# Moving the gated biases, splitting the combine around the transposes, and reordering the last expert loads

### What is the reference?

```python
logits = xf @ Wr + br
topk_logits, topk_idx = jax.lax.top_k(logits, TOP_K)      # TOP_K = 2
gates = jax.nn.softmax(topk_logits, axis=1)
combine = jnp.zeros((T, E)).at[jnp.arange(T)[:, None], topk_idx].add(gates)
out = jnp.zeros((T, W2.shape[-1]))
for e in range(E):                                        # E = 64
    h = jax.nn.relu(xf @ W1[e] + b1[e])                   # 256 -> 512
    y = h @ W2[e] + b2[e]                                 # 512 -> 256
    out = out + combine[:, e:e + 1] * y
```

### What does the change do?

The gated biases come ahead of the first `rows_T`, and the warming products there go from 15 to 2. From the second unit on, `combine` of the unit before is issued in two parts, two node tiles ahead of `hidden_T` and three behind it, and `rows_T` of the next unit comes behind them. ScalarE takes the relu ahead of the next unit's row copy, and VectorE adds the bias ahead of making the one-hot matrix. SyncE issues the overflow unit's four loads of first matrices, which wait for that slot's `hidden` only, ahead of its four loads of second matrices.

```diff
-WARM = (7, 6, 22, 8, 12, 15)
+WARM = (7, 6, 22, 8, 12, 2)
...
-            def load_expert(e, slot, h):
+            def load_over_w1(e, slot, h):
                 sp.dma_start(w1e(slot, h), f1[:, bass.ds(e, 1), :].rearrange("p a f -> p (a f)")).then_inc(s_w1[slot], 16)
+
+            def load_over_w2(e, slot, h):
                 sp.dma_start(w2e(slot, h), f2[:, bass.ds(e, 1), :].rearrange("p a f -> p (a f)")).then_inc(s_w2[slot], 16)

             sp.wait_ge(s_ovr, 1)
-            sp.wait_ge(s_g2, UNITS - RING + 1)
-            for h in range(PER):
-                e = sp.value_load(oexp[0:1, h:h + 1], min_val=0, max_val=EXPERTS - 1)
-                load_expert(e, UNITS % RING, h)
+            for load, freed in ((load_over_w1, s_g1), (load_over_w2, s_g2)):
+                sp.wait_ge(freed, UNITS - RING + 1)
+                for h in range(PER):
+                    e = sp.value_load(oexp[0:1, h:h + 1], min_val=0, max_val=EXPERTS - 1)
+                    load(e, UNITS % RING, h)
...
             for c in range(MAIN):                                   # ScalarE
+                if c >= 2:
+                    act.wait_ge(s_g2, c - 1)
+                relu(c, c % 2)
                 if c + 1 < MAIN:
                     if c >= 1:
                         act.wait_ge(s_g1, c)
                     copy_rows(c + 1, (c + 1) % 2)
-                if c >= 2:
-                    act.wait_ge(s_g2, c - 1)
-                relu(c, c % 2)
...
                 copy_hidden(c, c % 2)                               # VectorE
-                if c >= 2:
-                    dve.wait_ge(s_cb, c - 1)
-                make_pick(c % 2, slot_tok[:, c:c + 1], slot_gate[:, c:c + 1])
                 if c >= 1:
                     dve.wait_ge(s_hr, c)
                 if c == UNITS:
                     dve.wait_ge(s_b1o, 1)
                 bias_hidden(c, b1T[:, :, c * PER:(c + 1) * PER] if c < UNITS else b1o[:, :, :])
+                if c >= 2:
+                    dve.wait_ge(s_cb, c - 1)
+                make_pick(c % 2, slot_tok[:, c:c + 1], slot_gate[:, c:c + 1])
...
-            def combine(c, par):
-
-                pe.wait_ge(s_pk, c + 1)
-                pe.wait_ge(s_yc, c + 1)
-                for t in range(NT):
+            def combine(c, par, tiles=range(NT)):
+
+                if tiles[0] == 0:
+                    pe.wait_ge(s_pk, c + 1)
+                    pe.wait_ge(s_yc, c + 1)
+                for t in tiles:
                     ins = mm(total(t), pick[:, par, t, :], ys[:, par, :], start=False, stop=False, skip_group_check=True)
-                ins.then_inc(s_cb, 1)
+                if tiles[-1] == NT - 1:
+                    ins.then_inc(s_cb, 1)

             keep_warm(3, WARM[5])
             pe.wait_ge(s_gtc, 1)
-            pe.wait_ge(s_bic, 1)
-            pe.wait_ge(s_ixc, 1)
-            rows_T(0, 0, 0, 16)
             for t in range(NT):
                 ins = mm(total(t), GT[:, t * NP:(t + 1) * NP], fb2s[:, :], start=(t % 2 == 0), stop=False,
                          skip_group_check=True)
             ins.then_inc(s_gb, 1)
+            pe.wait_ge(s_bic, 1)
+            pe.wait_ge(s_ixc, 1)
+            rows_T(0, 0, 0, 16)
+
             for c in range(MAIN):
                 slot, par = c % RING, c % 2
                 pe.wait_ge(s_w1[slot], loads(c) if c < UNITS else loads(c) + 32)
                 pe.wait_ge(s_xtc, c + 1)
                 hidden(par, slot)
                 if c >= 1:
-                    combine(c - 1, (c - 1) % 2)
+                    combine(c - 1, (c - 1) % 2, range(2))
+                hidden_T(c, par)
+                if c >= 1:
+                    combine(c - 1, (c - 1) % 2, range(2, NT))
                 if c + 1 < MAIN:
                     rows_T(c + 1, (c + 1) % 2, (c + 1) % XG, 16 * ((c + 1) // XG + 1))
-                hidden_T(c, par)
                 pe.wait_ge(s_w2[slot], loads(c) if c < UNITS else loads(c) + 32)
                 result(c, par, slot)
```

More of the change, by code:

```diff
@@ L398, in _ @@
                             e = sp.value_load(oexp[0:1, bass.ds(j * PER + h, 1)], min_val=0, max_val=EXPERTS - 1)
-                            load_expert(e, over_slot, h)
+                            load_over_w1(e, over_slot, h)
+                            load_over_w2(e, over_slot, h)
                         sp.nop()
```

### What does the profiler show before the change?

How to read it: one execution, slowest core, us unless ns; L and a number is a source line. 1 busy time by engine, 2 the same in 40 slices (tenths; PEclk the granted TensorE clock), 3 DMA queues, 4 the chain that set the end, 5 groups by cost and what they waited for, 6 DMA issues and landing times.

```text
span 279.6 us, 6524 instructions
## 1 busy us (share of the span) xinstructions
PE 211.1 (76%) x2624; PEld 158.6 (57%) x2625; DVE 129.6 (46%) x354; ACT 77.7 (28%) x149; POOL 42.7 (15%) x65
## 2 busy tenths in 40 slices
PE   0358879687897886979777789777789777789762
PEld 0357668677675865875445556445556445556341
DVE  5899967799047838921204332323332212221212
ACT  0197856787023142101111111111111111111110
POOL 8501212123100003072111110111110100000000
PEclk9999998889999999759999999999999999999997
DMA  5799999400007024052999999999999999999403
GB/s 152 246 417 407 407 407 408 195 0 0 4 0 300 4 94 152 16 190 63 367 385 393 404 407 404 406 409 407 406 404 406 403 410 410 408 410 408 178 0 94
DMA packets 21558, 76.74 MB, mean 274 GB/s; under 512 B 2240, under 2 KB 3014, under 8 KB 21533
## 3 DMA queue, kind: packets, MB, share of 16 engines
q1 hardware_dynamic: 20562, 73.90, 67.8%
q0 software_dynamic: 816, 2.23, 2.6%
q10 hardware_dynamic: 154, 0.26, 0.3%
HBM read 75.08 MB, written 1.30 MB: 273 GB/s over the span
## 4 chain that ended last, share of the span: by engine, by line
PE 59%; DVE 16%; ACT 6%; issue 6%; DMA 6%; SPq 4%; POOL 1%; DVEq 1%; ACTq 0%; POOLq 0%
PE bank L1209 12%; PE bank L1200 10%; PE bank L1185 9%; PE bank L1003 7%; PE bank L1026 7%; DMA w_ring<-in_L_ffn_W 5%; PE bank L1080 4%; DVE nT_xw L916 4%; ACT edge_rows L632 3%; PE bank L1192 3%; DVE onehot_sources L748 2%; PE bank L1052 2%; SPq L383 2%; DVE edge_rows L707 1%; PE bank L1178 1%
## 5 line engine op out<-in xcount | busy, mean ns | idle before, releaser
L922 DVE COPY edge_rows<-bank 128x512 f32<-128x512 f32 x17 | 11.8, 692 | 75.3 <-PE bank L1185 75.3
L1200 PE MATMUL bank<-w_ring,edge_rows 128*32 128x256 f32 x448 | 27.1, 381 | 23.2 <-ACT edge_rows L632 23.2
L1026 PE MATMUL bank<-windows,onehot_sources 125*128 125x40 bf16 x1200 | 35.4, 183 | 8.5 <-issue 5.3
L1209 PE MATMUL bank<-adjacency,windows 128*125 128x256 f32 x170 | 41.2, 390 | 0.6 <-ACT adjacency L636 0.6
L1209 PEld LDWEIGHTS bank<-adjacency,windows 128*125 128x125 f32 x170 | 30.5, 187 | 18.3 <-issue 14.5
L1026 PEld LDWEIGHTS bank<-windows,onehot_sources 125*128 125x128 bf16 x1200 | 33.8, 98 | 11.9 <-issue 7.2
L1200 PEld LDWEIGHTS bank<-w_ring,edge_rows 128*32 128x32 f32 x448 | 15.8, 109 | 30.4 <-issue 25.4
L492 POOL DMA_INDIRECT xn_or_hT<-xf_rows,idx x17 | 17.5, 1029 | 88.0 <-PE bank L1178 79.1
L627 ACT ACTIVATE onehot_sources<-bank 128x256 f32<-128x256 f32 x17 | 6.5, 383 | 76.9 <-PE bank L1178 76.9
L1185 PE MATMUL bank<-w_ring,onehot_sources 128*32 128x512 f32 x224 | 27.0, 593 | 0.2 <-DMA w_ring<-in_L_ffn_W 0.2
L1003 PE MATMUL bank<-ident 128*128 128x128 f32 x152 | 24.4, 326 | 0.0
(11 more groups left out here) (183 smaller groups left out, 248.5 us busy)
## 6 DMA issues: line engine op xcount, KB each, us to landing
w_ring<-in_L_ffn_W SPq DMA_DIRECT2D x52, 1024.0 KB, 18.4
w_ring<-in_L_ffn_W SPq DMA_DIRECT2D x8, 512.0 KB, 15.4
adjacency<-in_L_ffn_W SPq DMA_DIRECT2D x3, 1024.0 KB, 18.5
onehot_sources<-in_L_ffn_W SPq DMA_DIRECT2D x3, 1024.0 KB, 18.2
gnn_parameters<-in_L_ffn_W SPq DMA_DIRECT2D x3, 1024.0 KB, 17.0
nT_xw<-in_L_ffn_W SPq DMA_DIRECT2D x3, 1024.0 KB, 18.5
xf_rows<-xn_or_hT SPq DMA_DIRECT2D x1, 640.0 KB
xs<-in_x SPq DMA_DIRECT2D x1, 560.0 KB
```

The lines of the kernel that those rows point to most:

```text
L1026: ins = mm(ps[buf][:, s * WIN:(s + 1) * WIN], S[:, buf, q, s * 128:(s + 1) * 128], Dw[:, buf, q, k, :], start=(q == 0 and k == 0), stop=(q ...
L1200: ins = mm(ps[3][rows, par * D:(par + 1) * D], hr[:, par, j, rows], w2e(slot, h)[:, j * D:(j + 1) * D], start=(j == 0), stop=(j == 3))
L1209: ins = mm(total(t), pick[:, par, t, :], ys[:, par, :], start=False, stop=False, skip_group_check=True)
```

### What were the times without the change?

| | before |
|---|---|
| time, median of 3 runs (lowest to highest) | 282.3 us (280.23 to 284.7) |
| the profiled execution's own time | 281.33 us |
| its span | 279.6 us |
| TensorE products busy | 211.1 us (76%) |
| VectorE busy | 129.6 us (46%) |
| ScalarE busy | 77.7 us (28%) |
| GpSimd busy | 42.7 us (15%) |
| mean granted TensorE clock | 0.964 |
| bytes moved by DMA | 76.74 MB, mean 274 GB/s |
| one load of two experts' matrices | 1024 KB, about 18.4 us from issue to landing |

### What was expected?

The prediction took the weight loads to set the expert loop's end. Its terms, 0.5 + 1.7 + 6.3 = 8.5 us, less 1.0 us for a lower clock, led to 274.8 us, range 271.5 to 279.0.

### What happened to the run time?

New time over old: 0.9872, so faster.

| | before | after |
|---|---|---|
| time, median (lowest to highest) | 281.85 us, 4 runs (280.23 to 284.7) | 278.97 us, 4 runs (276.58 to 280.56) |
| ratio after to before, 95% interval | | 0.9872 [0.9823, 0.9922] |
| span of the profiled execution | 279.6 us | 278.8 us |
| mean granted TensorE clock in it | 0.964 | 0.933 |
| TensorE products busy | 211.1 us | 217.7 us |

By the ratio the change takes about 3.6 us off (2.2 to 5.0), 1.3%; the two medians lie 2.9 us apart. That is a clear gain, and less than half of the 7.5 us forecast.

The account below looks back on a forecast made before the run.

Parts of the forecast that it names:

- The stream of weights sets the end: Expert loop: weight loads at 407 GB/s need about 10.3 us per unit, TensorE 8.37 us, so the loads bound it.
- little by itself: Split combine in the expert loop: fills TensorE's wait for relu, but TensorE then waits for loads; credited 0.5 us.
- The order's term: Overflow unit: all first matrices land 5.15 us before the last second one, hiding the hidden stage under that load; 6.3 us.
- The forecast unit of about 6.8 us: Expert loop: three of five combine tiles, 1.45 us of 2.42 us, fill the wait, bringing a unit to about 6.8 us.
- The tail: From the loads' end to the last result product, 6.4 us before: 6.3 us saved by hiding the hidden stage under loads.
- The move of the gated biases: Ahead of the first hidden product: 2.35 us leave, releasing the first refill; less 0.6 us for an exposed row copy, 1.7 us.
- The slots freed sooner: Weight ring in the expert loop: the split combine frees slots sooner, credited with 0.5 us.
- The clock at the end: Last units: waiting about 3 us per unit may lower TensorE's clock to the 0.50 level; 1.0 us set against the gain.
- the outcome given the larger chance: Whole kernel: faster by over 2%, chance 0.62; within 2% had 0.34, slower 0.04.

### Why was the prediction right in its direction and too large in its sizes?

**What made the kernel faster.** Two parts of the change together: the overflow unit's first matrices loaded ahead of its second ones, and the combine split so that a unit takes 6.94 us instead of 8.37. Without either of them the gain is gone. With the loads put back to their interleaved order and all else changed the kernel took 284.49 us, 2.6 us more than the kernel before by its ratio of 1.0091 [1.0057, 1.0125]. With the combine put back into one part, and the loads in the new order, it took 282.76 us, ratio 0.9997 [0.9969, 1.0024]. With both it took 278.97 us, ratio 0.9872, and with both beside the old head (fifteen warming products, the gated biases behind the first row transposes) 279.29 us, ratio 0.9872 [0.9812, 0.9932].

In the kernel before, TensorE's pace and the weight stream ended together: TensorE waited 0.23 us for the overflow unit's weights. Bringing the weights earlier then meets a TensorE that is not there yet (264.69 us, some 4 us after they landed). A faster TensorE only waits longer for weights that come last (6.96 us). Behind that long wait the hidden product ran at a granted clock of 0.50, and the path from it to the last result product took 7.65 us, against 5.18 at full clock. So the lower clock took about 2.5 us in the profiled execution with the interleaved loads. Both runs with one part put back kept the changed head. In the one with the new order of loads and the old combine the head made no difference: TensorE reached the overflow unit 145.5 us after the token-table products, as in the kernel before. The split without the new order, beside the old head or at full clock, was not run.

**The stream of weights sets the end.** The forecast was that a faster TensorE would run into the 407 GB/s stream. That is what happened: the late units wait 1.2 to 3.2 us for weights, and the rate stayed at 402 to 410 GB/s. The forecast gave the split "little by itself". That was right, but it priced the split and the order of loads as separate terms. The order's term holds only because the split is there. The forecast unit of about 6.8 us was close: 8.37 less the 1.45 us moved into the wait is 6.92, and 6.94 came out.

**The tail, forecast at 6.3 us.** The mechanism was right, the size too large. Between the end of the stream and the last result product lay 5.6 us before and 0.8 us after, a gain of 4.8 us. Two readings made the term too large. The forecast took the landing of the first matrices, 262.67 us, for the end of the stream; the windows show the stream lasting until about 263.5 us. And it took 5.15 us between the first and the second matrices' landing, where about 4.4 us came out (263.1 and 267.5 us), which leaves 0.8 us of the 5.18 us path uncovered. The stream does not stop at once: its rate falls from 397 to 16 GB/s within 4 us. The Trainium skill states, in "DMA: Bandwidth & Descriptors", section "Queues, rings and completion order", that one copy is split over up to 16 rings, one on each DMA engine, and that copies need not complete in the order in which they were issued. The falling rate would fit engines that finish at different times, but no run here shows the engines one by one.

**The move of the gated biases, forecast at 1.7 us.** This step failed. The first hidden product did start earlier, 11.3 us after the token-table products instead of 12.7. But what releases the first refill is its end, and it took 3.67 us at a granted clock of 0.50, 1.92 us before. The refill was issued 15.0 us after the token-table products, 14.7 before. I had priced the lower clock for the gated biases and not for the work behind them: with the 13 warming products gone, the clock was not yet back when the hidden product began. In all four profiles with two warming products the first hidden product took 3.1 to 3.7 us, in all four with fifteen 1.92 us. In time the head is worth nothing that could be measured either way. With the old head put back the ratio was 0.9872, the same as with the new one; with six warming products ahead of each of the last five hidden products as well it was 0.9892 with either head. Their intervals, about half a per cent to either side, leave room for an effect of 1 us or so.

**The slots freed sooner, forecast at 0.5 us.** Not seen. From the first refill to the end of the stream it was 131.8 us before and 133.6 us after in these executions, and 131 to 134 us in all profiles.

**The clock at the end, set against it with 1.0 us.** The forecast allowed for waits that lower the clock in the last units. The lapses exist. In the kernel after one late hidden product took 3.52 us behind a wait of 2.86 us, while two others took 1.92 us behind waits of 3.12 and 3.15 us. The Trainium skill, in "TensorE: Matmul & The Clock Gate", section "HAM oscillation — how this bites in real kernels", describes a loop whose waits for its next operand throttle the products behind each of them. This trace agrees in part: it happens behind some of such waits. Behind the overflow unit's wait nothing hides a lapse: the path from its hidden product to the last result product took 6.8 us in the profile with the old head put back and 7.65 us in the one with the interleaved loads, 5.18 us in the change. With six warming products ahead of each of the last five hidden products the kernel took 278.19 us, ratio 0.9892 [0.9829, 0.9954]. So a lapse there lengthens its own execution by 1.6 to 2.5 us, but what lapses cost the change on average is not shown: the times with and without those warming products differ by less than their scatter.

In sum: a forecast of 1.7 + 0.5 us at the head came to nothing, and the 6.3 us of the tail to about 4.8 us in the profiles. The 1.0 us set against it is neither shown nor excluded. The measured median lies inside the stated range by 0.03 us only, which is luck; the outcome given the larger chance, over 2% faster, did not come. What remains between 4.8 us and the 3.6 us by the ratio is within the interval. Whether it lies in a stream that ends a little later, as in the profiled pair, stays open: the profiles scatter by more than that.

### What carries over to other kernels?

Where two limits end together (an engine's pace and a stream of loads), undo each part of a change by itself before crediting it: here the change without one of its two halves gave 0 or a loss, and with both 1.3%. When work is moved ahead of a release, price the releasing instruction at the clock it will then have, and price its end, not its start. In a kernel bound by loads, order the last loads by when they are used, and see what work can then hide under the last ones.

### What did the runs show of the hardware that was not expected?

Two stretches of nearly continuous work on TensorE did not bring the clock back in the same time. In the kernel before, 30 warming instructions of 128 rows from 121.3 us on were followed by a granted clock of 0.97 in the window of 126 to 128 us. In the kernel after, 4 of them and then ten gated-bias instructions of 64 rows kept the engine at work from 122.65 to 129.7 us, and the granted clock stayed at 0.50 until about 142 us, across waits of 0.6 to 1.1 us. What of the two kinds of work makes the difference was not tried.

A wait of about 3.2 us for weights was followed by a hidden product of 1.92 us in some cases and of 3.2 to 3.6 us in others, even within one execution. In the kernel with the gated biases moved but fifteen warming products ahead of them, one took 3.60 us behind a wait of 3.17 us, and the last 1.92 us behind one of 3.19 us.
